# A perceiver block on one core: one table value per expert tile, loaded behind the next tile's transposes, and the first two self-attention tiles prepared in the last pair of batches

## What was changed

In the experts TensorE loads one value for a tile, the number of its expert, and works out the three addresses in its registers; the load stands behind the transposes of that tile. The tables that held the three values go. The output product, residual, statistics and norm of the first two self-attention tiles move into the last pair of batches of cross-attention (groups 10 and 11 of 0 to 11), into buffers that both phases share; the normalising, transposing and copying of the last batch's context moves from the end of cross-attention to the start of self-attention, in front of the transposes of the second tile. The self-attention's output product reads `ctxT` directly, and the copies `cx` that ScalarE made for it go.

The diff, cut:

```diff
+                def first_seed(u):
+                    act.wait_ge(s["wba"], u + 1)
+                    rsqrt_seed(nc, act, g.ln["rseed"][:, u], g.ln["rlog"][:, u], g.ln["mv"][:, u, 1:2], g.cols[:, 9:10],
+                               s["wlog"], u + 1).then_inc(s["wseed"], 1)
+
                 def steps(i, room, guarded):
                     for group in range(GR):
                         for j, u in enumerate(units(group, room)):
                             exps(i, u, j)
+                        if not room and group == GR - 1:
+                            first_seed(0)
                         if group in (1, 7):
                             ctx_evac(i * 2 + group // 6)
                         project, turned, high = (projections(group + n, room) for n in (2, 1, 3))
@@ -1037,9 +1041,10 @@
                                 seed(i, project[j])
                         if group in (5, 11):
                             o_evac(i * 2 + group // 6, i, GROUP[group][-1])
+                        if not room and group == GR - 1:
+                            first_seed(1)
 
                 batches(act, "act", first, steps)
-                ctx_evac(B)
...
+                def first_rows(u):
+                    dve.wait_ge(s["wop"], u + 1)
+                    x = g.x[:, u, 0:D]
+                    nc.vector.tensor_tensor(x, x, psum[:, K_BANK, :], ALU.add).then_inc(s["wx"], 1)
+                    dve.wait_ge(s["wx"], 2 * u + 1)
+                    nc.vector.tensor_tensor(x, x, g.bo[:], ALU.add).then_inc(s["wx"], 1)
+                    dve.wait_ge(s["wx"], 2 * u + 2)
+                    nc.vector.bn_stats(g.ln["st"][:, u], x).then_inc(s["wbs"], 1)
+                    dve.wait_ge(s["wbs"], u + 1)
+                    nc.vector.bn_aggr(g.ln["mv"][:, u], g.ln["st"][:, u]).then_inc(s["wba"], 1)
+
+                def first_norm(u):
+                    dve.wait_ge(s["wseed"], u + 1)
+                    rsqrt_refine(nc, dve, g.ln["rs"][:, u], g.ln["rtmp"][:, u], g.ln["mv"][:, u, 1:2], LN_EPS, g.ln["rseed"][:, u],
+                                 s["wn1"], s["wn2"], u + 1).then_inc(s["wrs"], 1)
+                    dve.wait_ge(s["wrs"], u + 1)
+                    nc.vector.tensor_scalar(kc[:, u], g.x[:, u, 0:D], g.ln["mv"][:, u, 0:1], g.ln["rs"][:, u],
+                                            ALU.subtract, ALU.mult).then_inc(s["wxn"], 1)
+
                 def steps(i, room, guarded):
                     for group in range(1, GR + 1 if room else GR):
                         if group in (5, 11) and (group == 5 or room):
@@ -1166,13 +1190,14 @@
                         chunks(i, projections(group + 2, room))
                         if group in (1, 2):
                             second_keys(i, group - 1)
+                        if not room and group == GR - 2:
+                            dve.wait_ge(s["km"], projected(i, PROJ - 1))
+                            first_rows(0)
+                        if not room and group == GR - 1:
+                            first_norm(0)
+                            first_rows(1)
                     if not room:
-                        dve.wait_ge(s["oe"], B + 1)
-                        nc.vector.reciprocal(rinv[:], o_sb[:, :, :, HD]).then_inc(s["rc"], 1)
-
-                        dve.wait_ge(s["rc"], B)
-                        dve.wait_ge(s["ct"], B)
-                        normalise(B - 1, dve, nc.vector)
...
+                        first_norm(1)
...
+                def first_product(u):
+                    for k in range(KD):
+                        last = pe.matmul(psum[:, K_BANK, :], g.ctxT[:, k // 2, k % 2, u * P + SQ:(u + 1) * P + SQ], g.wo[:, k, :],
+                                         start=(k == 0), stop=(k == KD - 1))
+                    last.then_inc(s["wop"], 1)
...
+                            if not room and group == GR - 2 and j == 0:
+                                pe.wait_ge(s["kb"], projected(i, PROJ - 1))
+                                first_product(0)
+                        if not room and group == GR - 1:
+                            pe.wait_ge(s["wx"], 1)
+                            first_product(1)
...
-                turn_ctx(B)
...
-            ("expert", [P, TILES], F32), ("where", [P, TILES], F32), ("slot", [P, TILES], F32), ("upper", [P, TILES], F32),
-            ("lower", [P, TILES], F32), ("first", [P, TILES], I32), ("block", [P, TILES], I32), ("at", [P, TILES], I32),
-            ("need", [P, TILES], I32))}
+            ("expert", [P, TILES], F32), ("where", [P, TILES], F32), ("upper", [P, TILES], F32),
+            ("lower", [P, TILES], F32), ("first", [P, TILES], I32), ("index", [P, TILES], I32))}
...
-    r.link(dve, nc.vector.tensor_scalar(t["upper"][:], t["expert"][:], float(E_ // 2), None, ALU.is_ge))
-    nc.vector.tensor_scalar(t["lower"][:], t["expert"][:], float(E_ // 2), None, ALU.is_lt)
-    r.link(dve, nc.vector.scalar_tensor_tensor(out=t["slot"][:], in0=t["upper"][:], scalar=-float(E_ // 2),
-                                               in1=t["expert"][:], op0=ALU.mult, op1=ALU.add))
-    nc.vector.tensor_scalar(t["need"][:], t["expert"][:], 1.0, None, ALU.add)
-    nc.vector.tensor_scalar(t["block"][:], t["expert"][:], float(WBLOCK), None, ALU.mult)
-    r.link(dve, nc.vector.tensor_scalar(t["at"][:], t["slot"][:], float(D), None, ALU.mult))
+    nc.vector.tensor_copy(t["index"][:], t["expert"][:])
+    nc.vector.tensor_scalar(t["upper"][:], t["expert"][:], float(E_ // 2), None, ALU.is_ge)
+    r.link(dve, nc.vector.tensor_scalar(t["lower"][:], t["expert"][:], float(E_ // 2), None, ALU.is_lt))
...
-                def ctx_chunk(i, u):
-                    act.wait_ge(s["op"], before(i, u))
-                    nc.scalar.copy(cx[:, u].rearrange("p (g j) t -> p g j t", g=2),
-                                   g.ctxT[:, :, :, bass.ds((i * 2 + u) * P + SQ, P)]).then_inc(s["cx"], 1)
...
-                for u in range(2):
-                    ctx_chunk(0, u)
-                seed(0, 0)
-                seed(0, 1)
                 x_evac(0, 0)
                 x_evac(0, 1)
+                act.wait_ge(s["last_ct"], 1)
+                nc.scalar.copy(g.ctxT[:, :, :, B * SQ:(B + 1) * SQ],
+                               psum[:, PB, 0:2 * P].rearrange("p (g j q) -> p g j q", g=2, j=2)).then_inc(s["last_ce"], 1)
...
+                nc.vector.reciprocal(g.rinv[:], g.o_sb[:, :, :, HD]).then_inc(s["last_rc"], 1)
+                dve.wait_ge(s["last_rc"], 1)
+                for n, dst in enumerate((g.ctx, g.od)):
+                    nc.vector.tensor_tensor(dst[:], g.o_sb[:, n, :, 0:HD], spread(g.rinv[:, n], HD), ALU.mult).then_inc(s["last_np"], 1)
+                dve.wait_ge(s["last_np"], 2)
+                nc.vector.tensor_tensor(g.ctx[:], g.ctx[:], g.od[:], ALU.add).then_inc(s["last_on"], 1)
...
-                first_half(0, 0)
-                first_half(0, 1)
...
-                        last = pe.matmul(psum[:, OP, :], cx[:, u, k, :], wo[:, k, :], start=(k == 0), stop=(k == KD - 1))
+                        t = i * 2 + u
+                        last = pe.matmul(psum[:, OP, :], g.ctxT[:, k // 2, k % 2, t * P + SQ:(t + 1) * P + SQ], wo[:, k, :],
+                                         start=(k == 0), stop=(k == KD - 1))
...
-                for u in range(2):
-                    for half in range(2):
-                        out_product(0, u, half)
                 turn_x(0, 0)
+                pe.wait_ge(s["last_on"], 1)
+                transposes(pe, psum[:, PB, :], g.ctx[:].rearrange("p q d -> p (q d)"), g.ident[:], 2).then_inc(s["last_ct"], 1)
                 turn_x(0, 1)
...
                 def steer(j):
 
-                    return (table(pe, "block", j, 0, (E_ - 1) * WBLOCK), table(pe, "at", j, 0, (E_ // 2 - 1) * D),
-                            table(pe, "need", j, 1, E_))
+                    e = table(pe, "index", j, 0, E_ - 1)
+                    return e * WBLOCK, e % (E_ // 2) * D, e + 1 if j < E_ else E_
 
                 for u in range(2):
                     route_turn(g, pe, last, u, psum[:, TR + u, :])
@@ -2319,8 +2346,8 @@
                 turn(0)
                 for j in range(TILES + 1):
                     if j + 1 < TILES:
+                        turn(j + 1)
                         held.append(steer(j + 1))
-                        turn(j + 1)
                     if j < TILES:
                         gate_up(j, held[j][0], held[j][2])
```

More of the change, by code:

```diff
@@ L165, in prepare @@
         yd = sb("yd", [P, KC, B * DCA])
-        bq = sb("bq", [P, D])
-        bkd = sb("bkd", [P, D])
+        bq = g.o_sb[:].rearrange("p a q n -> p (a q n)")[:, 0:D]
+        bkd = g.kc[:, 2]
         bvs = sb("bvs", [P, 2 * KD])
@@ L183, in prepare @@
         qc = sb("qc", [P, 2, D])
-        sq = sb("sq", [P, 2, D])
+        sq = g.kc[:, 0:2]
         ss = sb("ss", [P, 2, H])
@@ L734, in cross_attention @@
         s = Sems(nc, ctx, "xa")
-        kc = sb("kc", [P, 3, D])
```

(37 more changed lines are left out.)

## What the kernel has to compute

```python
x = x + xattn(layernorm(x), ctx)   # 16 heads of 32; keys and values from 1585 context rows, and a second,
                                   # separate attention over the last 16; both added, then @ Wo + bo
x = x + attn(layernorm(x))         # 16 query heads, 4 key/value heads, causal over 64 rows, @ Wo
x = x + moe_forward(layernorm(x))
def moe_forward(x):                # 8 experts, F = 192, top 2 of the router's scores
    weights = softmax(top2(x @ w_router.T))
    hidden = silu(x @ w_gate[e].T) * (x @ w_up[e].T)
    return sum over the two chosen e of weights[e] * (hidden @ w_down[e].T)
```

## Where the time went without the edit

| | |
|---|---|
| time, median of 3 runs (lowest to highest) | 1563.14 us (1561.02 to 1565.85) |
| profiled execution: time, span | 1561.08 us, 1559.2 us |
| granted TensorE clock, mean | 0.97 of full speed |
| busy: TensorE, VectorE, ScalarE, GpSimd | 92%, 56%, 50%, 33% of the span |

### Its profile

The page is one execution under the profiler, slowest core; times in us unless marked ns, Lnnn a source line. Parts: engine busy times, 40 slices in busy tenths (PEclk is TensorE's granted clock), DMA queues, the critical chain, the costliest instruction groups (busy, mean ns, idle before and its releaser), DMA issues. The chain is left out here.

```text
span 1559.2 us, 41587 instructions
## 1 busy us (share of the span) xinstructions
PE 1432.3 (92%) x15666; PEld 1194.8 (77%) x15666; DVE 877.1 (56%) x1985; ACT 782.4 (50%) x1575; POOL 520.5 (33%) x560
## 2 busy tenths in 40 slices
PE   6789999999999999999999999999997999846775
PEld 3368888888888888888888888888885766635664
DVE  7746555555655555565555556555552565556654
ACT  2245555555555565555556555555552333246332
POOL 3233333333333333333333333333330000107555
PEclk9989999999999999999999999999998999969998
DMA  6042001110111111020011101001101000147554
GB/s 241 19 150 74 29 29 35 68 29 29 74 29 29 36 67 29 29 74 29 29 38 64 29 29 74 29 29 40 47 2 58 1 18 18 49 151 209 116 118 93
DMA packets 38936, 91.22 MB, mean 59 GB/s; under 512 B 8135, under 2 KB 11722, under 8 KB 37258
## 3 DMA queue, kind: packets, MB, share of 16 engines
q1 hardware_dynamic: 31904, 72.38, 13.9%
q0 software_dynamic: 6432, 16.32, 4.5%
q10 hardware_dynamic: 434, 0.08, 0.0%
HBM read 71.93 MB, written 36.01 MB: 69 GB/s over the span
## 5 line engine op out<-in xcount | busy, mean ns | idle before, releaser
L1063 POOL TENSOR_TENSOR ksq<-kc 128x512 f32<-128x512 f32 x200 | 208.1, 1040 | 424.6 <-DVE kc L1108 422.5
L1108 DVE TENSOR_TENSOR kc<-psum,bk_sb 128x512 f32<-128x512 f32 x200 | 138.3, 691 | 240.3 <-PE psum L107 240.3
L973 ACT COPY v_sb<-psum 128x512 f32<-128x512 f32 x192 | 112.6, 586 | 281.1 <-PE psum L107 281.1
L987 ACT ACTIVATE probs<-psum 128x1024 f32<-128x1024 f32 x208 | 201.0, 1023 | 76.3 <-PE psum L1234 76.1
L1056 POOL TENSOR_TENSOR y_lo<-y_sb,y_hi 128x256 fp32r<-128x256 f32 x190 | 139.7, 735 | 234.6 <-ACT y_hi L946 234.5
L1234 PE MATMUL psum<-qbd,k 64*128 64x128 f32 x3328 | 211.9, 278 | 0.1
L1251 PEld LDWEIGHTS psum<-v_sb,probs 128*64 128x64 f32 x6144 | 186.9, 138 | 17.7 <-issue 17.5
L1114 DVE TENSOR_REDUCE kss<-ksq 128x16 f32<-128x512 f32 x200 | 136.4, 682 | 111.2 <-POOL ksq L1063 111.2
L1251 PE MATMUL psum<-v_sb,probs 128*64 128x33 f32 x6144 | 197.6, 224 | 0.0
L1234 PEld LDWEIGHTS psum<-qbd,k 64*128 64x128 f32 x3328 | 193.3, 188 | 4.5 <-ACT k L959 0.3
L107 PE MATMUL psum<-wk_hi,y_hi 128*128 128x512 f32 x400 | 177.4, 444 | 12.4 <-issue 10.3
(11 more groups left out here) (261 smaller groups left out, 2054.0 us busy)
## 6 DMA issues: line engine op xcount, KB each, us to landing
y_sb<-in_y SPq DMA_DIRECT2D x48, 512.0 KB, 3.7
slots_dram<-in_blank SPq DMA_DIRECT2D x9, 2080.0 KB
expert_raw<-in_experts SPq DMA_DIRECT2D x8, 1024.0 KB, 6.2
x_sb<-slots_dram SPq DMA_DIRECT2D x23, 260.0 KB, 2.8
x_sb<-in_x SPq DMA_DIRECT2D x1, 1536.0 KB, 10.7
wq<-in_wq SPq DMA_DIRECT2D x4, 256.0 KB, 4.9
xa_wo<-in_wo SPq DMA_DIRECT2D x1, 1024.0 KB, 12.1
y_tail<-in_y_tail SPq DMA_DIRECT2D x8, 128.0 KB, 21.4
```

Source lines behind the costliest of these rows:

```text
L987: nc.scalar.activation(probs[:, buf(u), :], psum[:, bank:bank + 2, :].rearrange("p a n -> p (a n)"), ACT.Exp, scale=SCALE).then_inc(s["ex" ...
L1063: nc.gpsimd.tensor_tensor(sq[:, buf(n)], kc[:, buf(n)], kc[:, buf(n)], ALU.mult).then_inc(s["ksq"], 1)
L1108: nc.vector.tensor_tensor(kc[:, buf(n)], psum[:, K_BANK, :], g.bk[:], ALU.add).then_inc(s["kb"], 1)
```

## Forecast, written ahead of the run

The prediction took TensorE's load waits in the experts and its idle at the handover as the time to win, with GpSimd as the experts' limit. 1563 - 31 (experts) - 10 (handover) = 1522 us, range 1506 to 1540.

## Timing with the edit

New time over old: 0.9714, so faster.

| | before | after |
|---|---|---|
| median, lowest to highest | 1562.78 us, 1561.02 to 1565.85 (4 runs) | 1519.05 us, 1514.57 to 1519.98 (4 runs) |
| span of the profiled execution | 1559.2 us | 1517.7 us |
| mean granted TensorE clock | 0.97 | 0.98 |

The ratio of the times is 0.9714, with a 95% interval of 0.9696 to 0.9732: 2.9% faster. 1522 us were predicted.

What follows compares the result with a forecast made beforehand.

Steps and rivals of the forecast that it cites:

- the loads' cost: Experts: TensorE's 40.5 us in 22 issue waits, 1.8 us a tile, come where three table values are loaded.
- this part: Experts: one load instead of three, behind the transposes, gains 31 us, nearly the whole wait in quick tiles.
- the one on the transposes: Experts: transposes issued ahead let part of the load run meanwhile; 40 us go if it hides wholly.
- cautious case: Experts: TensorE's issue waits are only cut to a third, so 40.5 x 2/3 = 27 us go.
- something given back to VectorE: Experts: part of the gain returns to VectorE and ScalarE steps that then come last; no separate size given.
- the limit: Experts: GpSimd's tiles are 4.45 us apart back to back, so at most 2.25 us a tile, 49 us, could go.
- The handover: From last attention copy to first self-attention query product: 20.5 us, of which 20.5 - 8 - 2 = 10 us gained.
- the price of the moved output products: Last pair of cross-attention batches: two moved products cost TensorE 1.98 us each, half in gaps; 2 us charged.
- the 20.5 us between the phases: Cross-attention to self-attention: normalising, transposes, change of block and a copy stay, some 8 us of the 20.5.

Runs made afterwards that it cites:

- the handover alone: The changed kernel with the experts' part undone: three tables and three loads in front of the next tile's transposes; 1550.9 us, ratio 0.9936.

## Afterwards

### Why the prediction held, and which of its steps did not

The kernel went from 1562.8 to 1519.1 us, ratio 0.9714 (0.9696 to 0.9732); 1522 us were predicted, within 1506 to 1540.

**The main cause is that TensorE's instruction stream loads one table value a tile and not three.** The forecast took the idle of TensorE in front of each tile's transposes for the loads' cost: 40.5 us in 22 waits named issue. That was right. With one load they are 5.5 us. With three loads put back in the changed kernel it took 1547.4 us (ratio 0.9919), with two 1538.8 us (0.9839); with the experts' part alone, put into the kernel before, it took 1532.4 us (0.9803), 30.4 us less. The forecast gave this part 31 us.

**The step that failed is the one on the transposes.** The forecast had the load run while the transposes, now issued ahead of it, were done: 27 us were to go with two loads of three, and what it counted beyond that came from the place. With the one load put back in front of the transposes the kernel took 1519.3 us (0.9730), the same within the intervals: the idle is 0.3 us in front of the transposes instead of 0.25 us in front of the products. With three loads the place was worth little too: 1550.9 us in front of the transposes and 1547.4 us behind them, where 1.97 us of idle stood in front of the products of a tile. One load is nearly hidden in either place, three in neither. The Trainium skill, Perfetto Trace Analysis, section "Sequencer Loop", says that an engine's sequencer pushes engine instructions into a queue for them and starts executing a control instruction in its microcode. A queue that still holds work while one load runs would agree with 0.3 us in either place; that this is the reason, and how long such a queue lasts, no run here shows.

**The wait is not in proportion to the loads.** The forecast's cautious case, a third of the loads for a third of the wait, would have left 13.5 us; 5.5 were left. From the transposes of the hidden values to the first product of the next tile the medians are 1.09, 2.27 and 2.72 us with one, two and three loads. Why the step to two adds 1.2 us and the step to three 0.45 is open; the kernels with one and two loads also do a product, a remainder and a sum in registers, the one with three does not, and no run took loads and arithmetic apart.

**The gain in the loop was not all idle.** From the first to the last SiLU of the experts the traces differ by 33.3 us. TensorE's idle time there fell by 26.4 us, from 42.0 to 15.7: the waits for the loads fell by 35.0, and those for VectorE's hidden values rose from 2.4 to 10.2 us, as the forecast expected in kind (something given back to VectorE). The other 6.9 us are TensorE's busy time, 105.6 us before and 98.6 after for the same 519 matmul records. It goes with the clock, which the forecast left out: 0.92 in the mean of the loop before and 0.98 after. In the kernel before six of 21 tiles had transposes of 0.84 to 1.09 us instead of 0.63, each behind 2.0 to 2.4 us of idle (three others behind such idle had not); behind the longest of these the granted clock was 0.54 for 3.5 us (0.5 is the lower level, 1.2 GHz). That the shorter idle raised the mean of the loop is not shown: with the experts' part alone the idle for the loads was as short (6.6 us), but the clock was 0.92 all the same, and the loop took 118.3 us instead of 114.3. That 31 us came out nearly as forecast is in part luck.

**GpSimd was named as the limit, 4.45 us a tile, and the late tiles stop just above it for another reason.** With GpSimd's addition left out from the third tile on, they stayed 4.57 us apart (4.59 us with it), while GpSimd stood idle 0.6 to 2.8 us in front of each tile's first scatter. TensorE was busy 18.8 of 20 us there in the changed kernel and 19.3 without the addition, at a granted clock of 1.00 in both; its own work sets that pace. Behind the last SiLU it is GpSimd that finishes last: from there to the end it took 16.7 us before, 18.4 after, and 15.7 without the addition. The early tiles are slower, (1434.02 - 1384.98) / 8 = 6.1 us; there the long waits of TensorE are for VectorE (2.99 us at 1417, 2.03 us at 1430), which also splits the weights in that stretch. That is read from the trace and was not tried by a run.

**The handover came out as forecast in part by luck.** 10 us were predicted; with the handover alone the kernel took 1550.9 us, 10.3 us less than before (0.9936, 0.9919 to 0.9952, which is 7.5 to 12.6 us). The term that failed is the price of the moved output products. The forecast took 1.98 us for one, from a row that has 4 records, and a whole product has 8: they take 3.60 and 3.70 us. The last two groups became 5.6 us longer, where 2 were reckoned. Against that 7.2 us were left of the 20.5 us between the phases, where 8 were reckoned. Together that is 13.3 - 5.6 = 7.7 us, the same in every trace with the moved handover. The 9.1 us by which the two traces differ at the last round of self-attention hold 1.4 us more, half from ahead of the handover and half from the rounds behind it. That is within what traces differ by anyway: these rounds took 151.2 to 153.0 us over all eight kernels, 151.4 in one whose handover was as before.

### What to carry to other kernels

Idle time that the profile lays to issue, at the same place of every round, can be the engine's own instruction stream: count the register loads that stand there, and load one value and derive the others in registers, before moving them about. Here going from three loads to two gave 0.45 us a tile, and going on to one gave 1.2 us more. When a row is used as a price, compare its count of records with that of the whole operation. And take a stretch that begins and ends in the same phase as the measure of a local change: the 7.7 us of the handover repeat to 0.1 us from trace to trace, where the whole times scatter by several us.

### What the runs showed of the hardware that was not expected

- Loads of a table value into TensorE's registers: between the transposes of the hidden values and the next tile's products one load a tile leaves 0.2 to 0.3 us of idle in the median, in front of the next tile's transposes or behind them; two leave 1.5 us (up to 1.7), and three 1.9 us behind them (up to 2.1) and 2.0 us in front in the kernel before (up to 2.4).
- A VectorE operation on 128 x 1 values took 0.21 us or nearly 2 us. Its median was 1.95 us before and 0.21 us after. In each of the 16 slow cases before and the 3 after, an addition of GpSimd (128 x 512, 1.3 us) began 0.3 to 0.65 us later and ended with it, and in none of the quick ones did one run beside it; with that addition left out its longest was 0.22 us. The rows of before, after, and the kernel without the addition (minimum/median/maximum ns):

```profile
L2209 DVE SCALAR_TENSOR_TENSOR moe_second<-x_sb,route_table_expert x23: 207/1948/1971, 1394.4 to 1541.0; 128x1 f32<-128x1 f32 x23
```

```profile
L2236 DVE SCALAR_TENSOR_TENSOR moe_second<-x_sb,route_table_expert x23: 206/210/1973, 1383.4 to 1497.8; 128x1 f32<-128x1 f32 x23
```

```profile
L2239 DVE SCALAR_TENSOR_TENSOR moe_second<-x_sb,route_table_expert x23: 209/210/216, 1380.5 to 1493.5; 128x1 f32<-128x1 f32 x23
```
